# A graph network's x[dst] gathers, split between the counting stage and the node pass

### Which function is being tuned?

```python
m = jax.nn.relu(x[src] + edge_attr_48)
neigh = jax.ops.segment_sum(m, dst, num_segments=100000)
x = _layernorm(x + (1.0 + eps[0]) * x + neigh)
# layer 2: ten steps of f = 0.9 * segment_sum(f[src] * edge_weight, dst) + 0.1 * x
# layer 3: relu(x W1[r] + b1) W2[r] at (src, edge_type), summed by dst, relu
# layer 4: segment_max of (x[dst] - x[src]) theta + x[src] phi, by dst
```

### What was edited?

The first 32 groups are fetched by GpSimd in the counting block, the other 68 in the node pass's block. The semaphore `n_late` is made before both; the wait for all 400 gathers stays at the end of the node pass. The addresses, sizes and number of the gathers are the same.

```diff
+EARLY = 32
...
+        s_late = sem("n_late")
+
         def fetch_dst(g, done):
...
+                @block.gpsimd
+                def _(pool):
+                    for g in range(EARLY):
+                        fetch_dst(g, s_late)
+
                 @block.scalar
                 def _(act):
                     def mark(i, b):
...
-            s_late = sem("n_late")
...
                 @block.gpsimd
                 def _(pool):
-                    for g in range(NG):
+                    for g in range(EARLY, NG):
                         fetch_dst(g, s_late)
                     pool.wait_ge(s_late, NG * 16 * T)
```

### What does the profiler show before the change?

How to read it: one execution, slowest core, us unless ns; L and a number is a source line. 1 busy time by engine, 2 the same in 40 slices (tenths; PEclk the granted TensorE clock), 3 DMA queues, 4 the chain that set the end, 5 groups by cost and what they waited for, 6 DMA issues and landing times. The chain is left out here.

```text
span 4790.5 us, 62717 instructions
## 1 busy us (share of the span) xinstructions
PE 2834.2 (59%) x9882; PEld 1512.3 (32%) x9882; DVE 3044.4 (64%) x7896; ACT 1274.6 (27%) x3949; POOL 2839.4 (59%) x2768
## 2 busy tenths in 40 slices
PE   4700000477777799999999948664222200996664
PEld 2500000133333366666666622211111100333332
DVE  8989992588888577777777748642333235664333
ACT  0023330132332244444444412111100001442111
POOL 0067777555555177767777766475655540665776
PEclk9955555687777799999999969877555555996555
DMA  2057773799999566679999857622433323232111
GB/s 67 0 160 213 219 214 84 117 181 176 177 176 166 151 169 165 168 157 165 167 170 167 161 111 210 156 71 53 61 49 46 42 55 102 66 72 46 38 37 28
DMA packets 751644, 578.92 MB, mean 121 GB/s; under 512 B 497075, under 2 KB 660092, under 8 KB 746564
## 3 DMA queue, kind: packets, MB, share of 16 engines
q1 hardware_dynamic: 593672, 429.40, 35.4%
q0 software_dynamic: 97280, 106.57, 19.3%
q10 hardware_dynamic: 60612, 42.15, 4.7%
HBM read 282.82 MB, written 301.55 MB: 122 GB/s over the span
## 5 line engine op out<-in xcount | busy, mean ns | idle before, releaser
L488 POOL DMA_INDIRECT xdst<-in_x,dstc x400 | 459.4, 1149 | 401.1 <-PEq L637 260.9
L1252 POOL DMA_INDIRECT out<-xob,ob x400 | 438.6, 1096 | 236.2 <-DVE xob L1366 134.8
L272 POOL DMA_INDIRECT gb<-nodes,ib x400 | 391.1, 978 | 292.7 <-ACT ib L845 192.7
L261 PE MATMUL bank<-ident,act 128*99 128x128 f32 x400 | 87.3, 357 | 782.1 <-DVE act L989 717.9
L272 POOL DMA_INDIRECT parent<-upper_rows,ib x400 | 392.0, 980 | 189.3 <-issue 121.6
L292 PE MATMUL bank<-chosen,rec 128*6 128x512 bf16 x1200 | 375.8, 479 | 0.9 <-DVE chosen L279 0.9
L272 POOL DMA_INDIRECT cgb<-layer,ib x160 | 169.6, 1060 | 258.6 <-ACT ib L2144 212.1
L261 PEld LDWEIGHTS bank<-ident,act 128*99 128x99 f32 x400 | 66.2, 224 | 790.5 <-issue 790.5
L1288 PE MATMUL bank<-hm,w 128*112 128x512 f32 x600 | 300.8, 640 | 0.0
L266 PE MATMUL bank<-ident,scan 99*128 99x99 f32 (+2 forms) x1120 | 198.9, 307 | 156.0 <-DVE scan L1957 101.5
L1305 PE MATMUL bank<-bxT,w 121*128 121x512 f32 x600 | 276.7, 597 | 10.7 <-ACT bxT L1198 10.7
(11 more groups left out here) (296 smaller groups left out, 7227.7 us busy)
## 6 DMA issues: line engine op xcount, KB each, us to landing
nodes<-wt SPq DMA_DIRECT2D x40, 1286.2 KB
edges<-gb ACTq DMA_DIRECT2D x100, 194.0 KB
run_rows<-tb SPq DMA_DIRECT2D x100, 194.0 KB
upper_rows<-tb SPq DMA_DIRECT2D x100, 194.0 KB
xa<-upper_rows SPq DMA_DIRECT2D x100, 194.0 KB
parent_rows<-parent SPq DMA_DIRECT2D x100, 194.0 KB
kb<-edge_keep SPq DMA_DIRECT2D x100, 192.0 KB
lsb<-edges SPq DMA_DIRECT2D x200, 96.0 KB
```

The costliest lines, as they stand in the source:

```text
L261: last = nc.tensor.transpose(slot(dst_ps[0:w, :], t), rows_sb[:, t, c0:c0 + w], ident[:, :])
L272: yield nc.gpsimd.indirect_dma_start(out=dst[s][:, t, 0:width], out_offset=None, in_=table, in_offset=bass.IndirectOffsetOnAxis(ap=ib[s][: ...
L488: nc.gpsimd.indirect_dma_start(out=xdst[:, k * F:(k + 1) * F], out_offset=None, in_=a["x"], in_offset=bass.IndirectOffsetOnAxis(ap=dstc[:, ...
L1252: nc.gpsimd.indirect_dma_start(out=out, out_offset=bass.IndirectOffsetOnAxis(ap=ob[s][:, t:t + 1], axis=0), in_=xo[s][:, t, :], in_offset= ...
```

### What were the times without the change?

| | |
|---|---|
| median of 3 runs | 4838.02 us (4836.48 to 4844.4) |
| span of the profiled execution | 4790.5 us |
| VectorE busy in it | 3044.4 us (64%) |
| TensorE busy | 2834.2 us (59%) |
| GpSimd busy | 2839.4 us (59%), x2768 |
| of that, the gathers into `xdst` (L488) | 459.4 us, x400, from 264.8 to 863.6 us |
| counting stage | about 48 to 262 us |
| GpSimd busy, 100 to 250 us | 0.00 us |
| VectorE busy, 100 to 250 us | 149.97 us |
| VectorE busy, 700 to 900 us | 61.94 us |
| GpSimd busy, 700 to 900 us | 140.89 us |

### What happened to the run time?

New time over old: 0.9786, so faster.

| | us |
|---|---|
| before, median of 4 runs | 4838.36 (4836.48 to 4844.4) |
| after, median of 4 runs | 4735.93 (4726.39 to 4738.02) |
| ratio | 0.9786, 95% interval 0.9773 to 0.98 |
| span of the profiled execution, after | 4736.2 |

The change takes 102 us off, 2.1%. The forecast was 4741 us.

A forecast was written before the change was run, and what follows sets the result against it. GpSimd's 400 gathers, issued beside the node pass, were taken to bound the kernel. Their 107 us tail, less 10 us for last stores, gives 97 us gained: 4838 - 97 = 4741 us, 8 times in 10 between 4715 and 4795 us.

The forecast's parts named there:

- GpSimd's tail behind the node pass: After VectorE's last node instruction near 756 us, about 86 of 400 gathers still run; the whole 107 us leaves the path.
- The node pass was bound by the gathers' issue: In the node pass, GpSimd issuing 400 gathers sets the end; the last starts at 863.57 us, VectorE idles 121.4 us.
- The 128 moved gathers fit under the comparisons: In the counting stage, 128 gathers take 159 to 201 us, beneath VectorE's 213.6 us of comparisons.
- VectorE bounds what is left: In the node pass, the 272 gathers left end at 692 us, ahead of VectorE's 756 us.
- The strongest way to a slower kernel: In the counting stage, comparisons keep GpSimd out, adding 159 us: 4900 us; half of that gives 4790 us; slower 0.09.
- The second term: At the node pass's end, about 10 us given back for its last stores, which now land in the open.

### Why was the prediction right?

The main cause is that GpSimd's tail behind the node pass is gone. In the kernel before, the gathers of x[dst] ran until 864 us while VectorE had ended the node pass at 756 us, and VectorE waited 121.4 us for the next stage; with 32 of 100 groups issued in the counting stage it waits 10.8 us, the next stage begins 106.8 us earlier, and the kernel takes 4735.93 instead of 4838.36 us.

- **The node pass was bound by the gathers' issue, not by VectorE or the DMA.** This held. With 16 groups moved, the last gathers still ended behind VectorE, from 760 to 778 us, and the kernel took 4764 us; with 24 moved they ended in time and it took 4734 us, no worse than with 32. If each moved group had paid the same, 24 groups would have given about 4762 us.
- **The 128 moved gathers fit under the comparisons of the counting stage.** This held. They were forecast at 1.24 to 1.57 us each and took 1.35 us; the last started at 220 us, 43 us before the stage's last instruction. VectorE's comparisons took 213.2 us against 213.6 us. The stage's last instruction came 2.5 us later than before. A version with the early gathers replaced by one memset ended the stage only 0.8 us sooner than the changed kernel beside it, so most of the 2.5 us is not the gathers', and its cause is open. The Trainium skill, "SBUF — State Buffer", section "Who interferes with whom", says that a VectorE instruction in a 2-port mode contends with GpSimd: the one that issues first holds the shared ports for its whole length, and the other blocks. No run shows in which mode `hot_at` works; this comparison does 800 16-bit elements in about 0.36 us, where the two-input one, `hot_no`, does 512 in 0.68 us. The gathers beside them took 1.03 us on average, 0.94 us being the time of one alone, so the comparisons cost a gather 0.1 us on average. The starvation that this section would lead one to fear did not show; whether that is because each instruction is short was not tried.
- **VectorE bounds what is left.** This held. The last late gather started at 695 us, forecast 692, with VectorE running until 760 us; leaving out all 272 late gathers gave 4746.15 us against 4745.93 us, and shortened the stage itself by 7 of 506 us.
- **The strongest way to a slower kernel**, 159 us of gathers pushed behind the comparisons, did not come with 128 gathers. The comparisons never kept GpSimd out. With 256 gathers a tail did appear in the counting stage, but for want of room: 157 were issued beside VectorE's work, and the rest ran on until about 391 us, with 1.63 us of work for VectorE in 128 us. That kernel took 4859 us, slower than the kernel before at 4842 us beside it.
- **The size.** The sum was 107 us of tail gone, less 10 us given back for the last stores, now in the open: 97 us. The second term was wrong in kind. From the last instruction to the next stage's first it takes 10.8 us now, and before it took 12.9 us from the last gather's end, so the seam costs as much on either side and cancels. Against it stood 2.5 us in the counting stage and 1.3 us in the node pass, and about 4 us more behind the seam, since of 106.8 us there 102.4 arrive at the end. That is within what the later stages vary by between kernels that are the same there: 13 us in one case, which stays unexplained. The same change gained 115 us in another set of runs, where the kernel before took 4861.21 and the changed one 4745.93 us. So the mechanism gives about 107 us up to the seam, and that the time came within about 5 us of the 4741 us forecast is in part luck.

A follow-up found no better version. Moving one of VectorE's eight large operations per chunk to GpSimd made the kernel 22 us slower, because VectorE's small instructions waited for the 1.81 us product, which ate the relief, and because GpSimd's last product stood behind eight gathers, which made the next stage start 14 us later; four buffers for a stored tile in the next stage gave 4689.0 against 4684.2 us. Moving 24 groups is as good as moving 32, and leaves more room in the counting stage.

### What carries over to other kernels?

When an engine ends a stage alone and sits idle in the stage before, move only as much as closes the gap: work out for each stage which engine ends last, with the issue pace measured beside that stage's neighbours (here 1.35, 1.58 and 1.25 us for the same gather). Past that point nothing is gained (24 and 32 groups are equal), and once the stage before is full the tail reappears there (64 groups cost 17 us more than none). An idle engine is not free room for every kind of work: 272 gathers beside VectorE lengthened its stage by 7 us in 506, but 40 products cost VectorE all of the 46 us that they took off it. And the last piece of work that a stage needs should not stand behind work that could have been issued earlier.

### What did the runs show of the hardware that was not expected?

- GpSimd's product of two SBUF tiles held up VectorE instructions of 20 elements until it ended: 1.70 against 0.19 us, and 2.47 against 0.18 us. The second of these had started 0.61 us ahead of the product, beside a gather, and ended with the product all the same. VectorE's own large products were hardly stretched (means of 1155 and 1176 ns against 1153 and 1159), one other large operation was (1261 against 1158 ns). The Trainium skill, "SBUF — State Buffer", section "Who interferes with whom", describes an exclusive lock on a shared port pair; these rows agree in that the VectorE instruction stood still and did not run slower in proportion. They do not show the one with the earlier start going first: the 2.47 us one had it.
- The same gather was issued every 1.25 us with VectorE idle, every 1.35 us beside 16-bit comparisons and every 1.58 us beside the node pass, with its float32 products. The node pass also loads and stores, and no run separates the two.
- The unchanged kernel took 4796 to 4861 us in different sets of runs, on different chips, each set narrow in itself. ScalarE's wait for one tile's stores was 60 to 73 us in two profiles and 216 us or more in the others with two buffers, though the time of a set does not follow that wait alone: 4842 and 4861 us both have the long one.
